# Selective-scan layer of a four-layer kernel: the side work of the next chunk placed anew over the 16 steps, one semaphore per block for the copies of delta and dx, separate slots and loads for B and C

**Trace summary.** How to read it: one execution, slowest core, us unless ns; L and a number is a source line. 1 busy time by engine, 2 the same in 40 slices (tenths; PEclk the granted TensorE clock), 3 DMA queues, 4 the chain that set the end, 5 groups by cost and what they waited for, 6 DMA issues and landing times. The chain is left out here.

```text
span 12911.8 us, 156608 instructions
## 1 busy us (share of the span) xinstructions
PE 9142.2 (71%) x43276; PEld 5069.1 (39%) x43276; DVE 7588.9 (59%) x11084; ACT 5936.0 (46%) x9766; POOL 5717.4 (44%) x4357
## 2 busy tenths in 40 slices
PE   8999999999965566666666666666666666666555
PEld 6777777777743222222222222222222222222233
DVE  3232223232269566666666666666666666666699
ACT  2323223232345455555555555555555555555455
POOL 0000000000023366666666666666666666666633
PEclk9989899898976677777777777777777777777766
DMA  1011010101112233333333333333333333333322
GB/s 31 15 19 24 15 29 15 29 15 20 19 57 79 75 98 106 96 103 104 97 104 102 99 104 98 103 105 95 105 101 100 106 98 102 105 96 105 93 80 77
DMA packets 726855, 975.93 MB, mean 76 GB/s; under 512 B 263089, under 2 KB 362162, under 8 KB 726802
## 3 DMA queue, kind: packets, MB, share of 16 engines
q1 hardware_dynamic: 726802, 975.35, 28.0%
HBM read 664.74 MB, written 109.05 MB: 60 GB/s over the span
## 5 line engine op out<-in xcount | busy, mean ns | idle before, releaser
L1084 DVE TENSOR_TENSOR_SCAN mamba_state<-mamba_ps,mamba_carry,mamba_inflow 128x512 f32<-128x512 f32 x3072 | 3717.7, 1266 | 1390.7 <-ACT mamba_ps L1225 626.4
L1349 POOL TENSOR_TENSOR mamba_state<-mamba_state,mamba_bc_all 128x1536 f32<-128x1536 f32 x1024 | 3519.9, 3437 | 188.2 <-POOL mamba_carry L1344 188.2
L1225 ACT ACTIVATE mamba_ps<-mamba_spread,mamba_a_neg 128x512 f32 (+1 forms) x3072 | 1953.1, 680 | 513.5 <-DVE mamba_state L1084 512.8
L379 POOL COPY conv_staged<-conv_wide 64x480 f32 x320 | 184.8, 580 | 3386.1 <-PE conv_ps L399 1703.5
L1070 DVE TENSOR_TENSOR mamba_inflow<-mamba_spread,mamba_ps 128x1024 f32<-128x1024 f32 x1024 | 1246.7, 1218 | 652.6 <-DMA mamba_spread<-mamba_raw 540.0
L1438 PE MATMUL mamba_ps<-mamba_state,mamba_fold 128*64 128x512 f32 x6144 | 1569.0, 654 | 50.6 <-POOL mamba_state L1349 50.6
L1328 POOL TENSOR_TENSOR mamba_inflow<-mamba_spread,mamba_bc_all 128x512 f32<-128x512 f32 x1024 | 1298.2, 1268 | 231.2 <-DMA mamba_spread<-mamba_raw 231.2
L1425 PE MATMUL mamba_ps<-mamba_raw,mamba_ident 128*128 128x512 f32 x768 | 581.4, 849 | 1046.5 <-ACT mamba_back L1205 603.3
L1344 POOL TENSOR_TENSOR mamba_carry<-mamba_state,mamba_ones 128x3 f32<-128x3 f32 x1024 | 199.4, 195 | 2321.6 <-DVE mamba_state L1084 2313.7
L420 PE MATMUL conv_ps<-conv_w_sq,conv_square 128*100 128x96 f32 x9600 | 1112.8, 252 | 0.0
L320 ACT ACTIVATE conv_square<-conv_ps 128x500 f32<-128x500 f32 x960 | 563.6, 587 | 1079.4 <-PE conv_ps L408 1079.4
(11 more groups left out here) (131 smaller groups left out, 14199.5 us busy)
## 6 DMA issues: line engine op xcount, KB each, us to landing
mamba_bc_all<-bc_rows SPq DMA_DIRECT2D x2048, 256.0 KB, 4.1
mamba_spread<-mamba_raw SPq DMA_DIRECT2D x768, 256.0 KB, 5.0
mlp_tok<-x SPq DMA_DIRECT2D x256, 192.0 KB, 2.4
conv_normed<-in_x SPq DMA_DIRECT2D x16, 1536.0 KB, 16.7
conv_image<-in_x SPq DMA_DIRECT2D x16, 1536.0 KB, 10.1
x<-conv_image SPq DMA_DIRECT2D x16, 1536.0 KB, 9.4
x<-mlp_tok SPq DMA_DIRECT2D x128, 192.0 KB, 1.9
mamba_tok<-x SPq DMA_DIRECT2D x128, 192.0 KB, 3.3
```

The source lines that it names most:

```text
L1084: v.tensor_tensor_scan(state[:, i % STATES, j, :], ps[:, DECAY_BANK + j, :], inflow[:, i % 2, j, :], start, ALU.mult, ALU.add).then_inc(st ...
L1225: ins = s_.activation(ps[:, DECAY_BANK + j, :], spread_of(n, i % 2, 0)[:, j, :], ACT.Exp, scale=a_neg[:, j, i // 2:i // 2 + 1])
L1349: g_.tensor_tensor(state[:, i % STATES, :, :], state[:, i % STATES, :, :], bc_all[:, i % C_SLOTS, 1, :].unsqueeze(1).to_broadcast([128, JB ...
```

**Timings so far.**

| what | value |
|---|---|
| time, median of 3 | 12874.56 us (12859.74 to 12915.95) |
| the profiled execution's own time | 12913.63 us, its span 12911.8 us |
| granted TensorE clock, mean of the span | 0.801 |
| first scan starts, last scan starts | 4424.1 us, 12239.6 us: 122.1 us for each of the 64 chunks |
| VectorE busy in the whole span | 7588.9 us (59%) |
| ScalarE, GpSimd, TensorE busy | 5936.0 (46%), 5717.4 (44%), 9142.2 us (71%) |

**Task.**

```python
xz = einsum('blc,ec->ble', ln_c(x), W_in); xs, z = split(xz, 2)      # d_inner 192
xc = silu(sum(xp[:, k:k + L, :] * conv_w[:, k] for k in range(3)) + conv_b)
dbc = einsum('bld,ed->ble', xc, W_x); dt, Bm, Cm = dbc[..., :6], dbc[..., 6:22], dbc[..., 22:]
delta = softplus(einsum('blr,dr->bld', dt, W_dt) + b_dt)
dA = exp(delta[..., None] * A); dBu = delta[..., None] * Bm[:, :, None, :] * xc[..., None]
def step(h, inp):
    dA_t, dBu_t, C_t = inp
    h = dA_t * h + dBu_t
    return (h, einsum('bdn,bn->bd', h, C_t))
y = (ys + xc * D) * silu(z)
return x + einsum('blc,cd->bld', y, W_out.T)                          # 16 images, L 4096, d_state 16
```

**Change tried.** The order of the side work is changed on all five engines. The first projection and the transposes of chunk n+2 move to steps 14 and 15 of chunk n; the six projections, their reads and the SiLUs end at step 4 instead of 5; the softplus terms are made in two parts (block 0, then blocks 1 and 2); the three sums of delta stand at steps 9, 10 and 11 on TensorE and their reads at steps 10, 11 and 12 on ScalarE, one a step; delta*x (`to_dx`) is made between the second and the third scan of those steps. The copies of a block start one to two steps earlier and count on a semaphore of their own. The output of chunk n-1 is at steps 8 and 12 of TensorE, 8 and 13 of VectorE. B and C lie in tiles of their own: each step has two loads of B (five steps ahead) and two of C (four steps ahead), instead of two loads that bring both. The number of computing instructions of a chunk changes only by the split softplus terms (four more on ScalarE).

```diff
-        bc_all = sb("bc_all", [128, C_SLOTS, 2, T])
+        b_all = sb("b_all", [128, C_SLOTS, T])
+        c_all = sb("c_all", [128, C_SLOTS, T])
...
-        spread_loaded = sem("spread_loaded")
+        spread_loaded = [sem(f"spread{j}_loaded") for j in range(JB)]
...
-            def load_bc(m, i):
-
+            def row_of(m, i, first, q):
+
+                at = first + i % 2 * N + i // 2 * 2 + q
+                return bc_rows[bass.ds(m % 2, 1)].rearrange("s r t -> (s r) t")[at:at + 1, :].to_broadcast([64, T])
+
+            def load_b(m, i):
                 for q in range(2):
-                    at = i % 2 * N + i // 2 * 2 + q
-                    rows = bc_rows[bass.ds(m % 2, 1)].rearrange("s (w r) t -> (s r) w t", w=2)[at:at + 1]
-                    sp.dma_start(bc_all[64 * q:64 * q + 64, i % C_SLOTS, :, :],
-                                 rows.to_broadcast([64, 2, T])).then_inc(bc_loaded[i % C_SLOTS], 16)
+                    sp.dma_start(b_all[64 * q:64 * q + 64, i % C_SLOTS, :], row_of(m, i, 0, q)
+                                 ).then_inc(b_loaded[i % C_SLOTS], 16)
+
+            def load_c(m, i):
+                for q in range(2):
+                    sp.dma_start(c_all[64 * q:64 * q + 64, i % C_SLOTS, :], row_of(m, i, 2 * N, q)
+                                 ).then_inc(c_loaded[i % C_SLOTS], 16)
...
-                                     raw[64 * b:64 * b + 64, :, j, :]).then_inc(spread_loaded, 16)
+                                     raw[64 * b:64 * b + 64, :, j, :]).then_inc(spread_loaded[j], 16)
...
             def body(n, first, last):
                 for i in range(N):
-                    if i == 7 and not last:
-                        store_bc(n + 1)
-                    if i == N - C_SLOTS and not last:
+                    if i == N - C_SLOTS - 1 and not last:
                         sp.wait_ge(bc_stored, (n + 2) * 16)
                         settle(sp)
+                    if i < N - C_SLOTS or not last:
+                        sp.wait_ge(part_ready, n * N + i + 1)
+                        settle(sp)
                     if i < N - C_SLOTS:
-                        sp.wait_ge(part_ready, n * N + i + 1)
-                        load_bc(n, i + C_SLOTS)
+                        load_c(n, i + C_SLOTS)
                     elif not last:
-                        sp.wait_ge(part_ready, n * N + i + 1)
-                        load_bc(n + 1, i + C_SLOTS - N)
-                    if i in (11, 12, 13) and not last:
-                        spread_out(n + 1, i - 11)
-                    if i == 14 and not first:
+                        load_c(n + 1, i + C_SLOTS - N)
+                    if i < N - C_SLOTS - 1:
+                        load_b(n, i + C_SLOTS + 1)
+                    elif not last:
+                        load_b(n + 1, i + C_SLOTS + 1 - N)
+                    if i == 5 and not last:
+                        store_bc(n + 1)
+                    if i in (9, 10, 11) and not last:
+                        spread_out(n + 1, i - 9)
+                    if i == 13 and not first:
...
                 for j in range(JB):
                     if j == DVE_J:
+                        if i in (10, 11, 12) and prepare:
+                            to_dx(n + 1, i - 10)
...
-                    scan(n, i)
+                    scan(n, i, not last)
                     if i == 8 and not (isinstance(n, int) and n + 2 >= COUNT):
                         statistics(n + 2)
-                    if i == 11 and not last:
-                        to_dx(n + 1, 0)
-                    if i == 12 and not last:
-                        to_dx(n + 1, 1)
-                        to_dx(n + 1, 2)
+                    if i == 8 and not first:
+                        to_result(n - 1, 0)
                     if i == 13 and not first:
-                        to_result(n - 1, 0)
-                    if i == 14 and not first:
                         to_result(n - 1, 1)
...
+            def to_e(m, js, count):
+                act.wait_ge(v_read, m * JB + js.stop)
+                s_.activation(e[:, js, :], logs[:, js, :], ACT.Exp, scale=-1.0).then_inc(e_ready, 1)
...
                 for j in range(JB):
+                    if i == 0:
+                        act.wait_ge(spread_loaded[j], (n + 1) * SPREADS)
+                        settle(act)
...
             def body(n, first, last):
                 more = not (isinstance(n, int) and n + 2 >= COUNT)
                 for i in range(N):
+                    if not last:
+                        if i == 0:
+                            to_raw(n + 1, 0)
+                        if i == 2:
+                            to_raw(n + 1, 3)
+                        if i == 4:
+                            to_raw(n + 1, 5)
+                        if i == 6:
+                            to_dbc(n + 1)
+                        if i == 7:
+                            to_v(n + 1, 1)
+                        if i == 8:
+                            to_e(n + 1, BLOCKS_1_2, 2)
+                        if i == 9:
+                            to_back(n + 1, BLOCK_0, 1)
+                    if i == 15 and more:
+                        to_u(n + 2, 1)
                     if i < N - 2:
                         copy_b(n, i + 2)
                     elif not last:
                         copy_b(n + 1, i + 2 - N)
-                    if not last:
-                        if i == 0:
-                            to_u(n + 1, 0)
-                            to_u(n + 1, 1)
-                        if i in (1, 2, 3):
-                            to_raw(n + 1, 2 * i - 2)
-                            to_raw(n + 1, 2 * i - 1)
-                        if i == 5:
-                            silus(n + 1)
-                        if i == 6:
-                            to_dbc(n + 1)
-                        if i == 7:
-                            to_v(n + 1, 0)
-                            to_v(n + 1, 1)
-                        if i == 8:
-                            to_v(n + 1, 2)
-                            to_e(n + 1)
-                        if i == 9:
-                            to_log(n + 1)
-                        if i == 10:
-                            to_back(n + 1)
-                        if i == 11:
-                            to_delta(n + 1, 0)
-                            to_delta(n + 1, 1)
-                        if i == 12:
-                            to_delta(n + 1, 2)
-                    if i == 13 and more:
-                        guess_root(n + 2)
-                    if i == 14 and more:
-                        normalize(n + 2)
+                    if i in (10, 11, 12) and not last:
+                        to_delta(n + 1, i - 10)
                     if i < N - 1:
                         decay_of(n, i + 1)
                     elif not last:
                         decay_of(n + 1, 0)
+                    if not last:
+                        if i == 0:
+                            to_raw(n + 1, 1)
+                        if i == 1:
+                            to_raw(n + 1, 2)
+                        if i == 3:
+                            to_raw(n + 1, 4)
+                        if i == 4:
+                            silus(n + 1)
+                        if i == 6:
+                            to_v(n + 1, 0)
+                        if i == 7:
+                            to_v(n + 1, 2)
+                            to_e(n + 1, BLOCK_0, 1)
+                        if i == 8:
+                            to_log(n + 1, BLOCK_0, 1)
+                        if i == 9:
+                            to_log(n + 1, BLOCKS_1_2, 2)
+                        if i == 10:
+                            to_back(n + 1, BLOCKS_1_2, 2)
+                    if i == 10 and more:
+                        guess_root(n + 2)
+                    if i == 12 and more:
+                        normalize(n + 2)
+                    if i == 14 and more:
+                        to_u(n + 2, 0)
...
-                    if i == 13 and more:
+                    if i == 10 and more:
                         refine(n + 2)
...
             def body(n, first, last):
+                more = not (isinstance(n, int) and n + 2 >= COUNT)
                 for i in range(N):
+                    if not last:
+                        if i == 0:
+                            project_in(n + 1, 1)
+                            project_in(n + 1, 2)
+                        if i == 1:
+                            project_in(n + 1, 3)
+                    if i == 1 and not first:
+                        accumulate(n - 1, N // 2 - 1)
+                    if not last:
+                        if i == 2:
+                            project_in(n + 1, 4)
+                        if i == 4:
+                            project_in(n + 1, 5)
                     if i == 4:
                         skip(n)
-                    if i % 2 == 0 and i >= 4:
-                        accumulate(n, i // 2 - 2)
```

(157 more changed lines are left out.)

**Estimate beforehand.** The prediction took VectorE's stalls in the scan layer, 922 of 3000 us, to set the end. From 12875 us it took 1520 for four waits and 150 for decays: 11205, given as 11200 us, between 10800 and 11600.

**Effect.** The kernel now needs 10.0% less time.

The changed kernel takes 11613.4 us (median of 4; 11578.6 to 11628.4) against 12895.3 us: a ratio of 0.9004, 95% interval 0.8972 to 0.9037. A chunk of the scan layer lasts 101.8 us instead of 122.1 us (first scan at 4389.8 us, last at 10906.2 us); 20.3 us x 64 = 1300 us of the 1335 us between the two profiled executions, so nearly all of the gain lies there. The forecast, 11200 us with 11600 us as its upper bound, was right in the direction and about 410 us too low.

The account below looks back on a forecast made before the run.

Parts of the forecast that it names:

- Four waits, 85% of them gained: Scan layer, VectorE: waits for copies, delta, issue and a chunk's last sum, 1790 us of the layer; 85% gained, 1520 us.
- the hold marked issue: VectorE's stall marked issue, nearly all one long hold by two sums of delta in one step: 194.1 of 3000 us.
- TensorE's late last sum: VectorE's wait for a chunk's last sum, 103.3 of 3000 us; to go, the sum being done two steps before its read.
- the 15%: The part of the 1790 us in the scan layer not counted as gained, since three sums still have to be awaited.
- Waits for decays a quarter lower: VectorE's waits for decays, 613 us of the scan layer, fall by a quarter, 150 us, through spread projections and earlier B.
- The rival in the forecast: Projections ahead of ScalarE's copy and decay delay all 1024 steps: 2458 us of decay waits, not 613; 12930 us; slower 0.03.
- A wait that was put at nothing: VectorE's wait for TensorE's output in the scan layer, for which the prediction had no term.

**Why the forecast had the direction right and came out 410 us too low.**

**The main cause.** The kernel became 10% faster (0.9004) because VectorE, which does the work that sets the end in the scan layer, waits 17.6 us a chunk instead of 37.5, in 64 chunks. Half to two thirds of the gain is the delta part: the sums of delta one a step, read and multiplied inside the step, and the copies that follow them, one to two steps earlier. With that part put back (two reads of sums in one step, delta*x after the scans, late copies) and the rest of the change kept, the kernel took 12235.8 us, 0.9497; with one semaphore for all copies besides, 12440.2 us, 0.9655. In chunks, from the kernel before to the changed one: 122.1, 115.3 (all but the delta part and its semaphores), 112.0 (with a semaphore per block), 101.8 us (all). So the delta part is worth 10.2 us of the 20.3 where each block has its semaphore, and 13.5 us together with the semaphores. What it took away first is a ring: the second sum needs the PSUM bank that VectorE frees only after its scans, ScalarE waits for that sum (5.25 us in one chunk's timeline) with the next decay behind it, and VectorE's scan waits for that decay (5.99 us). TensorE's clock has a share in it: in the kernel before, the third sum of delta came after 6.99 us without work and took 6.17 us, in the changed kernel after 1.50 us and took 3.67 us. No run separates that share.

**Four waits, 85% of them gained: right in size, in part by luck.** The forecast took away the waits for copies, for delta, the hold marked issue and TensorE's late last sum, 28.0 us a chunk, and left 15%. Of these four only 4.2 us of waiting for delta are left: 23.8 us a chunk or 1520 us gained, as forecast. Its reason for the 15% was that three sums still have to be awaited; only one, that of block 1, is. It also took the hold marked issue for nearly all one long hold; that hold is 6.0 of the 7.9 us, but the short ones went as well.

**Waits for decays a quarter lower: the step that failed.** It put them from 9.6 to 7.2 us a chunk, 150 us of gain. By name they fell to 2.9, but VectorE now waits 8.3 us for ScalarE's copy of B, which before it never did. Both mean that ScalarE is late; together they are 11.2 us, 100 us of loss in the layer instead of 150 of gain. The SiLUs with their table loads, 5.5 us of ScalarE in one piece, cost VectorE 4.2 us after and 4.85 us before: that hold hardly shrank and only changed its name, because they now stand ahead of a copy of B and no longer between a copy and a decay. All the other waits for ScalarE rose from 4.7 to 7.0 us, most of them behind reads of projections that stand ahead of the copy, and some of these reads wait for a TensorE at half speed (one projection took 6.52 us, and 3.71 us in the run with the copy moved). With the copy moved ahead of the reads alone the kernel took 11373.2 us, ratio 0.8843, 3.3 us a chunk less; in that run the second sum of delta was 1.8 us shorter by TensorE's clock, so the place of the copy is worth at most the other half. The rival in the forecast (projections ahead of ScalarE's copy and decay) was a true mechanism: 11.2 us a chunk are 716 us in the layer, where it needed 2458 us to make the kernel slower.

**A wait that was put at nothing.** The first half of the output was moved to step 8, and VectorE adds it at once: 1.7 us a chunk of waiting for TensorE's output. The last sum of states, which the forecast held done two steps before it is read, is still awaited for 0.5 us. Together 140 us; no run put either back. The terms add up: 1520 - 100 - 140 = 1280 us, against 1282 us measured. Such a close sum is partly chance, as the waits of one stretch were taken for all 64 chunks.

**What the parts outside the delta part do.** The semaphore per block is worth 3.3 us a chunk where the copies are late (0.9655 against 0.9497) and nothing where they are early (0.8995 with one semaphore, 0.9004 with three). Own slots for B and C alone gave 0.9925: ScalarE's wait for loads of B, 8.1 us a chunk, went, and a chunk became 1.5 us shorter. With the delta part and the single semaphore as before, the rest of the change had made a chunk 6.8 us shorter; the 5 us or so of it that are not B and C lie in the projections, the output and the sums of states. The 4.2 us wait for the last sum of a chunk is gone there, but no run has put these back one by one.

**What stays open.** The wait for delta of block 1, 4.2 us, was taken for a matter of one late softplus term. With that term made first the kernel took 11578.4 us, 0.8988, no faster. The wait did halve to 2.1 us, but then VectorE waited 1.2 us for delta of block 0, whose read stood behind the moved term, the second sum began when delta*x of block 0 was done, and the waits for B and decays rose. How much TensorE's half speed costs in all, and what splitting or moving the SiLUs would give, was not run.

**What to carry to other kernels.**

Where engines hand each other one PSUM bank in turn, give each hand-over a step of its own and put both of its ends inside the step: with two in one step put back, a ring of three engines and the sum after it held VectorE twice for 7 us, and a chunk took 112.0 us instead of 101.8. When side work is put ahead of what feeds the critical engine, add the waits for all that this helper makes (here decays and copies of B) into one number: a wait that falls under one name may stand under the next. A finer semaphore gave 3.3 us a chunk where the transfer was late and nothing where it was early, so first issue the transfer early. When a move of one instruction gives more than its own length, look at the granted clock of TensorE before and after.

**What the runs showed of the hardware.**

TensorE's matmuls ran at one of two speeds. The windows of the changed kernel around the second sum of delta (start and end, length, then busy us and instructions of PE, PEld, DVE, ACT, POOL, then the granted clock, the DMA share and GB/s) show the granted clock falling in the idle gap of 5.57 us (0.65 is a mean over that window), at 0.50 (1.2 GHz) in the window of the sum's first 3.5 us, and at 0.99 (2.4 GHz) after that:

```profile
8031.00:8035.60 4.60, 0.00 (x0) 0.00 (x0) 4.37 (x5) 3.87 (x7) 3.97 (x5) 0.65 0.26 85
8035.70:8039.20 3.50, 3.50 (x4) 1.47 (x5) 1.85 (x2) 0.72 (x3) 3.42 (x4) 0.50 0.87 204
8039.20:8042.00 2.80, 1.93 (x5) 0.57 (x3) 0.21 (x1) 0.83 (x2) 0.95 (x5) 0.99 0.91 241
```

The Trainium skill, "TensorE: Matmul & The Clock Gate", Part 1, says that the gate knows only half and full rate and depends on how busy the array has been; the rows agree. Here this turns a late start into a longer wait: the sum took 5.46 us after the gap of 5.57 us, and with the copy of B moved first 3.70 us after a gap of 1.81 us, from the same point of the step, so it ended 1.76 us later.

The long wait of a scan marked issue is a wait for a decay by the timeline of the kernel before: VectorE idled 5.99 us so, and its scan began 0.2 us after ScalarE had ended that decay. The name says only that the profile shows no releaser, and not that nothing was awaited.

A table load took 1.28 us, and the next instruction started within 0.02 us of its end (both loads around the SiLUs of the changed kernel). The Trainium skill, "ScalarE: Activation LUTs", What ACT_TABLE_LOAD costs, gives about 1283 ns for it, which agrees, and some 1380 ns of drain besides, which these rows don't show.

Loads of half the size landed sooner: the median from issue to landing fell from 4.1 us (256 KB) to 2.8 us (128 KB), and SyncE issued the pair in about 1.12 us instead of 1.48, so four loads a step took SyncE some 2.2 us instead of 1.5. They kept up: no wait of ScalarE or GpSimd for a load of B or C is left in the 3000 us.
